# A decoder of four gated layers, plain queries' stage: when the first keys are split, when the next columns are loaded, and when the maxima begin

## The chip, the cores and the metric

The kernel runs on one core of one Trainium2 chip. The metric is the device time of one execution in microseconds (us). A core has five engines that run beside each other and meet at semaphores: TensorE (PE in the profile, its weight loads PEld), VectorE (DVE), ScalarE (ACT), GpSimd (POOL) and SyncE (SP). SP does no arithmetic here: it issues the transfers, which the 16 DMA engines carry out.

## The reference, cut to what matters

Four layers, each an attention over a context and a feed-forward part, update `x` (16 batches of 56 rows, 256 wide). The change lies in layer 1, whose attention reads a long context (1500 rows of 64 per batch):

```python
q_big = jnp.einsum('bshk,hkq->bshq', q_hk, w_kc_q)
kv_rope = kv_c * cos[None] + _rotate_half(kv_c) * sin[None]
q_r = jnp.einsum('bshq,hqr->bhsr', q_big, W_qr)
k_r = jnp.einsum('bld,hdr->bhlr', kv_rope, W_kr)
scores = jnp.einsum('bhsr,bhlr->bhsl', q_r, k_r)
attn = jax.nn.softmax(scores, axis=-1)
ctx_c = jnp.einsum('bhsl,bld->bhsd', attn, kv_rope)
```

The kernel folds the query weights with `W_kr`, so that one projection of `x` gives queries that are multiplied directly with the rotated context, `kv_rope`. That rotated context serves as keys (channels on the partitions, "columns" in the kernel) and as values ("rows").

## The kernel before, in words

Each layer is a row of stages. A stage is one block in which every engine has a program of its own, written out by hand in order; the next block starts on all engines only when all five have come to the end of theirs. The stage of the change is `queries_plain` (line 1276), the one after it `latent_attention` (line 1642).

For the scores, the kernel uses keys in three forms, each in a buffer of its own, two batches (a pair, `p`) together: the whole keys (for the row maxima), and a high and a low part (for the exact scores). `first` is an object of `LatentFirst`, whose small methods do the work on them:

- `rope_keys(p)` on POOL: three products (L1116) and three sums (L1121) turn the loaded columns `rawT` into rotated keys, in place. It waits until six transfers of that pair have landed.
- `differ_keys(p)` on POOL (L1133): the keys from column 250 on are replaced by differences of neighbours.
- `whole_keys` (L1166) and `high_keys` (L1171, L1172) on ACT: rounded copies of the keys.
- `low_keys` on POOL (L1139, L1140): what the high part left out. It waits for `high_keys`. Once it is done, nobody reads `rawT` any more.
- `store_whole`, `store_high`, `store_low` on SP (L1069), two transfers each: they copy each half of the partitions to the other half.
- `load_columns(b)` on SP (L1063), three transfers each: the columns of batch `b`. They overwrite `rawT` and so wait for `low_keys`.
- `high_queries` on ACT (L1014), `low_queries` on POOL (L1018), `store_edges` on SP (L1026, two small transfers): the same splitting for the queries of batch 0; the edges are 64 columns that each half of the partitions needs from the other.
- `rope_rows` on POOL (L1148, L1153, L1157): the values of batch 0.

In the stage, PE projects the queries in 16 steps `n` (L1335, four matrix passes each) and ACT copies each result out (L1369). From step 11 on, PE puts scores for the maxima behind each step (L1344, 21 of them, 4 behind steps 11 to 14 and 5 behind step 15), and DVE reduces each to a maximum per row (L1384). Score 18 and those after it read the edges. ACT makes the whole keys behind step 0, the high queries behind step 7 and the high keys behind step 8. POOL's last work in the stage is `rope_keys` of pair 1, whose columns SP loads in this same stage.

The next stage begins with 12 matrix passes on PE that only keep it busy (L220), the transposed maxima (L1785), and the scores of batch 0.

Of the kernel before, what the change touches and what calls it, by code (L numbers as in the profile page):

```python
# [28 lines left out]
HP = NH // 2  # L29
# [871 lines left out]
def wait_from(eng, sem, value):  # L901

    if not (isinstance(value, int) and value <= 0):
        eng.wait_ge(sem, value)


def latent_outputs(a, norm):

    return dict(ps=norm.turned, folded=a.sem("folded"), taken=a.sem("folded_taken"))


def out_weights_tensor(pe, f, wkv, wo):

    for j in range(HP):
        out_weight_tensor(pe, f, wkv, wo, j)
# [11 lines left out]
def out_weights_scalar(act, f, fold):  # L927
    for j in range(HP):
        out_weight_scalar(act, f, fold, j)
# [346 lines left out]
def queries_plain(nc, g, d, q, fold, w, first):  # L1276


    with ExitStack() as ctx:
        a = Alloc(nc, ctx, "q1", g.arena)  # L1280
        wkv, wo, aw = w.wkv, w.wo, w.a_out
        norm = Norm(nc, a, g, moments=True)
        f = latent_outputs(a, norm)
        first.place()
        ps_z = a.ps("ps_z", [128, 2, 512])
        ps_y = a.ps("ps_y", [128, 2, 512])
        ps_q = a.ps("ps_q", [128, 2, 512])
        rest = PlainFold(a, w, range(HP // 2, HP), ps_z, ps_y, ps_q)
        q_done, q_taken = a.sem("q_done"), a.sem("q_taken")
        w.folding.close()  # L1290
        first.place_queries()
        first.maxima_made = True
        MAX, QTL = NH * S * 3 // 128, NH * S // 128
        parts = a.sb("parts", [128, 3, QTL])
        max_bank = lambda x: (norm.turned, ps_z, ps_y)[x % 6 // 2][:, x % 2, 0:first.THIRD]
        with nc.Block() as block:

            @block.sync
            def _(sp):
                sp.wait_ge(rest.a_done, HP // 2)  # L1300
                first.load_mask(sp)
                first.store_whole(sp, 0)
                first.store_edges(sp, 0)
                first.store_high(sp, 0)
                first.store_low(sp, 0)
                first.load_columns(sp, 2)
                first.load_columns(sp, 3)

            @block.gpsimd
            def _(pool):  # L1310
                pool.wait_ge(norm.xn_ready, NT)
                first.rope_keys(pool, 0)
                first.differ_keys(pool, 0)
                first.fill(pool)
                pool.wait_ge(rest.a_done, HP // 2)
                first.empty_queries(pool, norm)
                first.low_queries(pool, q, 0)
                first.low_keys(pool, 0)
                first.rope_rows(pool, 0)
                first.rope_keys(pool, 1)  # L1320

            @block.tensor
            def _(pe):
                for n in range(rest.steps):
                    rest.tensor_step(pe, n)
                norm.tensor(pe)
                pe.wait_ge(norm.xnT_ready, NT)
                out_weights_tensor(pe, f, wkv, wo)
                pe.wait_ge(rest.a_ready, HP // 2)
                def queries(n):  # L1330
                    h, j = n // HP, n % HP
                    if n >= 2:
                        pe.wait_ge(q_taken, n - 1)
                    for c in range(CC):
                        last = pe.matmul(ps_q[:, n % 2, 0:HALF], aw[:, j, c, :, :], g.xnT[:, c, h * HALF:(h + 1) * HALF],  # L1335
                                         start=(c == 0), stop=(c == CC - 1))
                    last.then_inc(q_done, 1)

                def score_for_max(x):
                    r, j, m = first.max_unit(x)  # L1340
                    if x == 18:
                        first.edges_here(pe, 0)
                    wait_from(pe, first.max_ready, x - 5)
                    pe.matmul(max_bank(x), first.max_queries(0, r, j), first.of_row(first.WHOLE, 0, r)[:, first.part(m)],  # L1344
                              start=True, stop=True, tile_position=(64 * r, 0)).then_inc(first.max_scores, 1)

                x = 0
                for n in range(2 * HP):
                    queries(n)
                    if n == 2 * HP - 5:  # L1350
                        pe.wait_ge(f["taken"], HP)
                        first.whole_here(pe, 0)
                        pe.wait_ge(first.qh_ready, 1)
                    for _ in range(0 if n < 2 * HP - 5 else 4 if n < 2 * HP - 1 else 5):
                        score_for_max(x)
                        x += 1

            @block.scalar
            def _(act):
                for n in range(rest.steps):  # L1360
                    rest.scalar_step(act, n)
                    if n == 2:
                        norm.root(act)
                norm.scalar_tiles(act)
                out_weights_scalar(act, f, fold)
                for n in range(2 * HP):
                    h, j = n // HP, n % HP
                    act.wait_ge(q_done, n + 1)
                    act.copy(q[:, j, h * HALF:(h + 1) * HALF], ps_q[:, n % 2, 0:HALF]).then_inc(q_taken, 1)  # L1369
                    if n == HP - 1:  # L1370
                        act.wait_ge(q_taken, HP)
                        first.high_queries(act, q, 0)
                    if n == 0:
                        first.whole_keys(act, 0)
                    if n == HP:
                        first.high_keys(act, 0)

            @block.vector
            def _(dve):
                norm.vector(dve)  # L1380
                for x in range(MAX):
                    dve.wait_ge(first.max_scores, x + 1)
                    r, j, m = first.max_unit(x)
                    dve.tensor_reduce(parts[:, m, j:j + 1], max_bank(x), X, ALU.max).then_inc(first.max_ready, 1)  # L1384
                dve.wait_ge(first.max_ready, MAX)
                dve.wait_ge(first.empty, 2)
                dve.tensor_reduce(first.mx[:, 0, 0:QTL], parts[:, :, :].rearrange("p m j -> p j m"), X, ALU.max).then_inc(first.maxima_ready, 1)
# [1556 lines left out]
def program(nc, d, out):  # L2944
    USED.clear()
    with ExitStack() as ctx:
# [14 lines left out]
        with ExitStack() as latent:  # L2961
# [16 lines left out]
            w.ctx.close()  # L2978

            w = latent_layer(nc, g, d, 1, queries_plain, later, TernaryWeights, first, magnitudes=g.magnitudes[:, :])  # L2980
            clear_semaphores(nc)

# [83 lines left out]
```

## Time and profile before

| | before |
|---|---|
| median of 3 runs | 1523.68 us |
| the three runs | 1523.68, 1518.54, 1523.92 us |
| the profiled execution | 1518.28 us |
| its span | 1516.5 us |
| outside the span | 1.8 us |
| PE busy (share of the span) | 1420.9 us (94%) |
| DVE busy | 875.5 us (58%) |
| ACT busy | 675.4 us (45%) |
| POOL busy | 664.1 us (44%) |
| mean granted clock of PE | 0.982 of full speed |

All times in the views are counted in us from the start of the span. A busy share is a mean over the whole program; the stage of the change takes from about 107 to 168.5 us, so the shares above say little about it. A row of a timeline gives the start, the length and the engine, then the line, the operation, what is written and read, and how often; in square brackets stands the idle time ahead of it and what ended that.

### The profile page before, as it was taken

Reading aid. Unit: us, or ns where it says so; the run is one execution under the profiler, and the core shown is the slowest. Engines: PE = TensorE matmul, PEld = TensorE weight load, DVE = VectorE, ACT = ScalarE, POOL = GpSimd, SP = SyncE. Lnnn points to the kernel's source line nnn. Section 1 sums busy time; section 2 is a strip of 40 time slices with the busy share of each in tenths; the row PEclk is TensorE's granted clock in tenths of the full one; section 3 lists DMA queues with packets and bytes.
Section 4 is the critical chain, followed back from the end, with each engine's and each line's share of the span. In section 5 each row is a group of like instructions: output and inputs, shape, how many; then the busy total and the mean of one; then the engine's idle time right before and its main releaser. Section 6 shows DMA issues by size and latency. Waiting matters only on the chain. (4 is left out here: it accounts for less than half of the span.)

```text
span 1516.5 us, 41451 instructions
## 1 busy us (share of the span) xinstructions
PE 1420.9 (94%) x18048; PEld 1095.8 (72%) x18060; DVE 875.5 (58%) x1634; ACT 675.4 (45%) x1005; POOL 664.1 (44%) x480
## 2 busy tenths in 40 slices
PE   7899599999999999889998999999999999888998
PEld 4584488888888877667665788888888779755566
DVE  6852476767667626876556656566666253486112
ACT  4544355555455443643113555554554434355221
POOL 1206574657557200642966746575572026221101
PEclk9999899999999999999998999999999999999999
DMA  7243245435553112206041453245420030073202
GB/s 174 84 113 81 74 115 121 102 76 120 115 128 80 31 49 73 103 16 163 13 102 47 105 125 83 67 109 122 109 68 26 17 114 0 27 288 106 86 25 67
DMA packets 56868, 133.64 MB, mean 88 GB/s; under 512 B 17276, under 2 KB 34236, under 8 KB 55952
## 3 DMA queue, kind: packets, MB, share of 16 engines
q1 hardware_dynamic: 55920, 129.15, 32.6%
q8 instruction: 144, 2.36, 0.7%
q0 software_dynamic: 768, 1.84, 0.4%
q14 instruction: 36, 0.29, 0.1%
HBM read 87.54 MB, written 5.51 MB: 61 GB/s over the span
## 5 line engine op out<-in xcount | busy, mean ns | idle before, releaser
L1899 DVE TENSOR_REDUCE latent_parts<-latent_psW 128x1 f32<-128x500 f32 x630 | 386.1, 672 | 204.0 <-PE latent_psW L1769 203.9
L1876 ACT ACTIVATE latent_w<-latent_psS 125x896 f32<-125x896 f32 x384 | 339.6, 917 | 323.6 <-PE latent_psS L1808 178.7
L1819 PEld LDWEIGHTS latent_psO<-latent_val,latent_w 125*64 125x64 f32 x10752 | 323.8, 138 | 29.7 <-issue 15.6
L1819 PE MATMUL latent_psO<-latent_val,latent_w 125*64 125x65 f32 x10752 | 341.2, 223 | 0.0
L1797 PE MATMUL latent_psS<-latent_qh,latent_keys 64*125 64x448 f32 x768 | 190.8, 430 | 10.3 <-ACT latent_w L1876 7.2
L1116 POOL TENSOR_TENSOR latent_rawT<-latent_rawT,latent_ropeT 128x1000 f32<-128x1000 f32 x48 | 110.3, 2325 | 138.0 <-DMA latent_rawT<-in_ctx_cols 104.3
L1769 PE MATMUL latent_psW<-latent_keys,latent_qh 64*128 64x500 f32 x630 | 164.7, 413 | 2.0
L1803 PE MATMUL latent_psS<-latent_ql,latent_keys 64*125 64x448 f32 x768 | 161.2, 364 | 0.0
L1800 PE MATMUL latent_psS<-latent_qh,latent_keys 64*125 64x448 f32 x768 | 161.1, 364 | 0.0
L1797 PEld LDWEIGHTS latent_psS<-latent_qh,latent_keys 64*125 64x125 f32 x768 | 79.4, 182 | 64.7 <-ACT latent_w L1876 55.5
L1018 POOL TENSOR_TENSOR latent_ql<-latent_q,latent_qh 128x448 fp32r<-128x448 f32 x32 | 36.6, 1144 | 165.0 <-PE latent_psS L1803 157.2
L1769 PEld LDWEIGHTS latent_psW<-latent_keys,latent_qh 64*128 64x128 f32 x630 | 84.5, 185 | 33.1 <-DVE latent_parts L1899 12.7
L1803 PEld LDWEIGHTS latent_psS<-latent_ql,latent_keys 64*125 64x125 f32 x768 | 88.9, 183 | 8.0 <-issue 0.4
L1800 PEld LDWEIGHTS latent_psS<-latent_qh,latent_keys 64*125 64x125 f32 x768 | 89.0, 184 | 3.1
L1619 POOL TENSOR_TENSOR q_u_roped<-q_u_roped 128x448 f32<-128x448 f32 x48 | 54.1, 1148 | 56.2 <-DVE q_u_roped L1609 55.9
L1609 DVE TENSOR_TENSOR q_u_roped<-q_ps_g,q_rope 128x448 f32<-128x448 f32 x96 | 53.2, 618 | 43.2 <-PE q_ps_g L1534 21.7
L1148 POOL TENSOR_TENSOR latent_turned_half<-latent_raw,latent_rope 125x384 f32<-125x384 f32 x64 | 63.4, 1012 | 3.8 <-DMA latent_raw<-in_ctx 3.8
L1916 DVE TENSOR_TENSOR latent_qM<-latent_psW,latent_mask 32x512 fp32r<-32x512 f32 x64 | 43.5, 680 | 33.9 <-PE latent_psW L1785 32.9
L1157 POOL TENSOR_TENSOR latent_val<-latent_raw,latent_turned_half 125x768 f32<-125x768 f32 x32 | 58.9, 1840 | 5.8 <-PE latent_psO L1819 1.8
L1153 POOL TENSOR_TENSOR latent_raw<-latent_raw,latent_rope 125x768 f32<-125x768 f32 x32 | 58.8, 1837 | 2.4
L1983 PE MATMUL out_ps<-latent_fold,latent_q 128*112 128x256 f32 x256 | 57.4, 380 | 1.8 <-PEq L1705 1.8
L1121 POOL TENSOR_TENSOR latent_rawT<-latent_rawT 128x500 f32<-128x500 f32 x48 | 58.8, 1253 | 0.0
(438 smaller groups left out, 2328.4 us busy)
## 6 DMA issues: line engine op xcount, KB each, us to landing
latent_keys<-latent_keys SPq DMA_DIRECT2D x96, 375.0 KB, 5.0
latent_rawT<-in_ctx_cols SPq DMA_DIRECT2D x32, 375.0 KB, 7.0
latent_rawT<-in_ctx_cols SPq DMA_DIRECT2D x64, 187.5 KB, 7.0
latent_raw<-in_ctx SPq DMA_DIRECT2D x32, 375.0 KB
experts_wgu<-in_L_gu SPq DMA_DIRECT2D x8, 1024.0 KB, 14.9
ffn_wdn<-in_L_dn SPq DMA_DIRECT2D x8, 512.0 KB, 8.5
latent_lanes<-in_L_lanes SPq DMA_DIRECT2D x32, 96.0 KB, 3.2
latent_ropeT<-in_rope_kT SPq DMA_DIRECT2D x4, 750.0 KB, 10.3
```

The source lines that it names most:

```text
L1116: pool.tensor_tensor(x[:, :, at], x[:, :, at], self.ropeT[:, :, at], ALU.mult).then_inc(self.product, 1)
L1121: pool.tensor_tensor(x[:, 0, at], x[:, 0, at], x[:, 1, at], ALU.add).then_inc(self.keys_roped, 1)
L1148: last = pool.tensor_tensor(self.turned_half[:, :, lo:lo + 32], self.raw[b % 2][:, :, hi:hi + 32], self.rope[:, 1, :, lo:lo + 32], ALU.mult)
L1153: pool.tensor_tensor(self.raw[b % 2][:, :, :], self.raw[b % 2][:, :, :], self.rope[:, 0, :, :], ALU.mult).then_inc(self.roped, 1)
L1157: pool.tensor_tensor(self.val[b % 2][:, :, 0:DC], self.raw[b % 2][:, :, :], self.turned_half[:, :, :], ALU.add).then_inc(self.val_ready, 1)
L1769: pe.matmul(psW[:, x % 3, 0:THIRD], n.max_queries(b, r, j), n.of_row(n.WHOLE, b, r)[:, n.part(m)], start=True, stop=True, tile_position=(6 ...
L1797: pe.matmul(to(r), n.of_row(n.HIGH, b, r)[:, at], rows(n.own(b), r), start=opens, stop=False, tile_position=(64 * r, 0), skip_group_check= ...
L1800: pe.matmul(to(r), n.of_row(n.LOW, b, r)[:, at], rows(n.own(b), r), start=False, stop=False, tile_position=(64 * r, 0), skip_group_check=True)
L1803: last = pe.matmul(to(r), n.of_row(n.HIGH, b, r)[:, at], rows(ql[b % 2], r), start=False, stop=not opens, tile_position=(64 * r, 0), skip_ ...
L1819: last = pe.matmul(sums[r:r + 64, c, :], w[t % ROUND][:, queries_of(c, r):queries_of(c, r) + 64], val[b % 2][:, t, :], start=(t == 0 and c ...
L1876: act.activation(w[t % ROUND][:, :].rearrange("p (h n) -> p h n", h=2), psS[0:KP, t % 2, :, 0:GH], ACT.Exp).then_inc(exp_done, 1)
L1899: dve.tensor_reduce(parts[:, m, j:j + 1], psW[:, x % 3, 0:THIRD], X, ALU.max).then_inc(max_ready, 1)
```

## The change

Nothing is computed otherwise; four pieces of work are put at other places in their engines' orders. On SP, the edges' store goes behind the loads of the next columns. On POOL, `low_keys` goes ahead of `low_queries`. On PE, the maxima's scores start behind step 10 and not 11, with 4 behind steps 10 to 12 and 3 behind steps 13 to 15 (21 as before). On ACT, `high_keys` goes from behind step 8 to behind step 2.

```diff
                 first.store_whole(sp, 0)
-                first.store_edges(sp, 0)
                 first.store_high(sp, 0)
                 first.store_low(sp, 0)
                 first.load_columns(sp, 2)
                 first.load_columns(sp, 3)
+                first.store_edges(sp, 0)
...
                 first.empty_queries(pool, norm)
+                first.low_keys(pool, 0)
                 first.low_queries(pool, q, 0)
-                first.low_keys(pool, 0)
                 first.rope_rows(pool, 0)
                 first.rope_keys(pool, 1)
...
-                    if n == 2 * HP - 5:
+                    if n == 2 * HP - 6:
                         pe.wait_ge(f["taken"], HP)
                         first.whole_here(pe, 0)
                         pe.wait_ge(first.qh_ready, 1)
-                    for _ in range(0 if n < 2 * HP - 5 else 4 if n < 2 * HP - 1 else 5):
+                    for _ in range(0 if n < 2 * HP - 6 else 4 if n < 2 * HP - 3 else 3):
                         score_for_max(x)
...
-                    if n == HP:
+                    if n == 2:
                         first.high_keys(act, 0)
```

`HP` is 8, so `2 * HP - 6` is step 10.

## Rows read from the trace of the kernel before

**Rows 1.** Stretches: length, busy time by engine, granted clock, DMA share, GB/s.

```profile
154.00:160.00 6.00, 0.00 (x0) 0.00 (x0) 2.46 (x5) 0.00 (x0) 2.52 (x2) 0.82 0.35 69
160.00:168.50 8.50, 0.00 (x0) 0.00 (x0) 0.00 (x0) 0.00 (x0) 7.84 (x5) 0.50 0.00 0
168.50:171.50 3.00, 2.95 (x13) 2.66 (x13) 0.06 (x1) 1.85 (x2) 1.78 (x3) 0.50 0.28 64
```

**Rows 2.** Timeline of POOL: start, length, engine, line, operation.

```profile
130.45 0.52 POOL L1006 MEMSET latent_qM<- 128x512 f32 x1
138.70 1.13 POOL L1018 TENSOR_TENSOR latent_ql<-latent_q,latent_qh 128x448 fp32r<-128x448 f32 x1 [7.72 <-ACT latent_qh L1014]
140.97 0.71 POOL L1139 TENSOR_TENSOR latent_keys<-latent_rawT,latent_keys 128x250 fp32r<-128x250 f32 x1 [1.15 <-ACT latent_keys L1172]
141.65 2.84 POOL L1140 TENSOR_TENSOR latent_keys<-latent_rawT,latent_keys 128x1250 fp32r<-128x1250 f32 x1
...
148.38 1.81 POOL L1157 TENSOR_TENSOR latent_val<-latent_raw,latent_turned_half 125x768 f32<-125x768 f32 x1
157.48 6.78 POOL L1116 TENSOR_TENSOR latent_rawT<-latent_rawT,latent_ropeT 128x1000 f32<-128x1000 f32 x3 [7.29 <-DMA latent_rawT<-in_ctx_cols]
164.22 3.62 POOL L1121 TENSOR_TENSOR latent_rawT<-latent_rawT 128x500 f32<-128x500 f32 x3
168.51 0.52 POOL L1737 MEMSET latent_qM<- 128x512 f32 x1 [0.67 <-POOLq L1296]
```

**Rows 3.** Timeline of SP: transfers issued, the length is that of the issuing.

```profile
128.88 1.16 SPq L1069 DMA_DIRECT2D latent_keys<-latent_keys  x2
...
140.92 4.69 SPq L1069 DMA_DIRECT2D latent_keys<-latent_keys  x4
145.66 4.88 SPq L1063 DMA_DIRECT2D latent_rawT<-in_ctx_cols  x6
```

**Rows 4.** Timeline of ACT.

```profile
129.91 0.53 ACT L1369 COPY latent_q<-q_ps_q 128x448 f32<-128x448 f32 x1 [0.62 <-PE q_ps_q L1335]
...
138.93 0.53 ACT L1369 COPY latent_q<-q_ps_q 128x448 f32<-128x448 f32 x1 [0.38 <-PE q_ps_q L1335]
...
139.66 1.24 ACT L1172 CAST latent_keys<-latent_rawT 128x1250 fp32r<-128x1250 f32 x1
140.80 0.54 ACT L1369 COPY latent_q<-q_ps_q 128x448 f32<-128x448 f32 x1
```

**Rows 5.** Timeline of all engines, PE and DVE at the maxima.

```profile
143.33 0.50 PE L1344 MATMUL q_ln_turned<-latent_keys,latent_qh 64*128 64x500 f32 x2
...
143.86 1.26 DVE L1384 TENSOR_REDUCE q_parts<-q_ln_turned 128x1 f32<-128x500 f32 x2 [27.00 <-PE q_ln_turned L1344]
...
145.68 0.49 PE L1344 MATMUL q_ps_y<-latent_keys,latent_qh 64*128 64x500 f32 x2
...
153.29 0.38 PE L1344 MATMUL q_ps_z<-latent_keys,latent_qh 64*128 64x500 f32 x1
...
156.32 0.18 DVE L1387 TENSOR_REDUCE latent_mx<-q_parts 128x7 f32<-128x21 f32 x1
```

**Rows 6.** Stretches of 2 us in which the stage's transfers run.

```profile
132.00:134.00 2.00, 2.00 (x7) 1.07 (x6) 0.00 (x0) 0.53 (x1) 0.00 (x0) 1.00 0.63 183
...
142.00:144.00 2.00, 2.00 (x9) 0.70 (x7) 0.14 (x1) 1.01 (x2) 2.00 (x1) 1.00 0.97 192
...
154.00:156.00 2.00, 0.00 (x0) 0.00 (x0) 2.00 (x4) 0.00 (x0) 0.00 (x0) 1.00 1.01 201
```

**Rows 7.** Line 1026, the edges' stores, from issue to landing, 100 to 240 us.

```profile
DMA to landing us min/median/max: 1.7/4.4/9.2
```

**Rows 8.** Timeline of POOL in the next stage, the same products beside DVE's reductions.

```profile
210.81 6.90 POOL L1116 TENSOR_TENSOR latent_rawT<-latent_rawT,latent_ropeT 128x1000 f32<-128x1000 f32 x3 [8.59 <-DMA latent_rawT<-in_ctx_cols]
```

**Rows 9.** Timeline of PE, twelve passes that keep it busy, after a long gap and amid work.

```profile
168.55 2.90 PE L220 MATMUL latent_psO<-all_ident 128*128 128x128 f32 x12 [14.88 <-PEq L1296]
...
674.38 1.50 PE L220 MATMUL ffn_ps_t<-all_ident 128*128 128x128 f32 x12
```

## The prediction

> **What bounds the kernel now.** I read the page first. Its busy shares make PE the engine of the whole program, but they are means over stages, and its chain of work that ended last lies wholly in the last feed-forward part, behind many blocks. So neither view says what this stage waits for; I went to the stretches of the stage and then engine by engine through the timeline. The reader is to see in [rows 1] that for the last 14.5 us of the stage PE does nothing, that ACT does nothing, that DVE stops early in the first of the two stretches, and that POOL alone works. [rows 5] date this: PE's last score ends at 153.29 + 0.38 = 153.67 and DVE's last reduction at 156.50. [rows 2] show POOL waiting 7.29 us for the columns of the next pair, starting on them at 157.48, ending at 164.22 + 3.62 = 167.84, and the next stage opening at 168.51. The columns were late because they were issued late [rows 3]: SP issues them at 145.66, behind the low part's store, which waits for POOL's low keys (140.97 to 144.49), which waited 1.15 us for ACT's high keys, which stand behind step 8 [rows 2, 4]. The end of the stage is thus a chain ACT, POOL, SP, transfer, POOL, and this is the chain that the change pulls forward.
>
> **ACT.** The copy of step 2 starts at 129.91 and that of step 8 at 138.93 [rows 4]: 9.02 us apart, six steps of 1.50. The high keys follow step 8's copy and end at 139.66 + 1.24 = 140.90; behind step 2 they would end at 131.88. The differences that they read are done earlier, since POOL is already past its memsets by 130.97 [rows 2]. Their 1.5 us push the copy of step 3 back, as they push that of step 9 now: that one starts at 140.80, 0.4 late (138.93 + 1.50 = 140.43). PE needs the bank only two steps on, 1.5 us after, and the copy of 0.54 fits. Cost 0; without that cover it would be at most the 0.4 us, on PE, which does not end the stage.
>
> **POOL.** It is free at 130.97 and idle until 138.70 [rows 2]. The two low-key instructions (3.52 us from 140.97 to 144.49) start 0.07 after the high keys, at 131.95, and end at 135.47, inside that idle time. The low queries keep their place at 138.70 to 139.83, since they wait for the high queries, which do not move. The values then take the 144.49 to 150.19 of now at 139.9 to 145.6. No work is added, and POOL is free well ahead of the columns.
>
> **SP and the transfers.** Every issue past the whole keys' store moves. The high store goes out at 131.95 (before: 140.92), the low store at 135.5, the six column loads from 145.66 - 9.02 = 136.64 to 141.5, and the two edge stores behind them, their wait (about 138.6) being long over. By issue alone the columns would be usable at 157.48 - 9.02 = 148.46. But the queue carries bytes too. High, low and columns are 4 x 375 KB + 1500 KB = 3.07 MB and took from about 142 to 156, 14 us at some 219 GB/s, with [rows 6] at 192 near the start and 201 at the end. The whole keys' store (0.77 MB) runs from about 130 and fills 0.63 of the stretch 132 to 134, so ends at about 133.3 [rows 6]. The high store, whose data would start at 131.95 + 1.1 = 133.0, meets its last 0.3 us. From there the queue is never empty, so I add 0.3: columns at 148.8.
>
> **POOL again.** Products and sums take 10.36 us (157.48 to 167.84). They now run beside DVE's reductions. The same three products beside reductions took 6.90 in place of 6.78 [rows 8], so I add 0.12: the end is at 148.8 + 10.5 = 159.3. The same 0.67 to the next stage gives 159.9. Against 168.51 that is 8.6 us.
>
> **PE and DVE.** They must not be later than 159.3. The first scores go out one step earlier, at 143.33 - 1.50 = 141.83; the whole keys are there by about 134 and the high queries by 138.6. A step with four scores takes 145.68 - 143.33 = 2.35 [rows 5]; one with three takes 1.50 (no scores) to 2.35, and I take 2.25 since the row with four is the nearest. The groups start at 141.8, 144.2, 146.5, 148.9, 151.1 and 153.4, the last score ends at 154.1 (154.4 at the most), 0.4 later than before, as the scores are cut into six groups and not five. DVE needs (156.32 - 143.86) / 21 = 0.59 per maximum, and now has three and not five left after the last group opens: 153.4 + 0.5 + 3 x 0.59 + 0.2 = 155.9, against 156.5. Neither ends the stage, so the earlier maxima bring nothing by themselves: POOL is next late by over 3 us. Alone, without the moved keys, this edit would be worth 0.
>
> **The edges, the added risk.** Score 18 is the first of the last group, at 153.4. Behind it on PE stand two more scores and the end of the block, and DVE waits for these. The edges are issued at 141.5 to 142.7, or 2 us later when the queue pushes back, behind 1.5 MB of columns. Landing takes 1.7 to 9.2 us in this trace [rows 7]: 143.2 at the least and 153.9 at the most. I take 149, just behind the columns. At the upper end 0.5 us of PE is lost, which POOL hides. The row's longest value belongs to stores behind other transfers, which is what one would fear here. The Trainium skill states, in "DMA: Bandwidth & Descriptors", section "Queues, rings and completion order", that each DMA engine takes descriptors in ring order; by that rule the edges can't overtake the columns, and the sum would stay as it is, since the columns come 4.6 us ahead of score 18.
>
> **The clock.** PE stands still from 153.67 to 168.55 and its granted clock is 0.82 on the mean of 154 to 160 and 0.50 thereafter [rows 1], that is 1.2 of 2.4 GHz. So 0.82 x 6 = t + (6 - t) / 2 gives a fall at 157.8. The twelve passes that open the next stage then take 2.90, against 1.50 at the full clock [rows 9], and the transposed maxima stand behind them. With the change PE rests only from 154.1 to 159.9, 5.8 us, longer than the 4.1 after which it fell here. I take the same fall, and 0 for this term; the bounds are a gain of 1.4 (it doesn't fall) and a loss of about 1.4 (it comes back that much later). The skill's page "TensorE: Matmul & The Clock Gate", Part 1, says that idleness throttles the array and that its monitor runs free of the program, so that the moment varies; by it the sum could be off by either bound.
>
> **The sum.** 9.0 (six steps) - 0.3 (queue) - 0.1 (products beside reductions) = 8.6 us, made against the profiled execution: 1518.28 - 8.6 = 1509.7. That execution and one run (1518.54) lie 5 us below the other two runs (1523.68 and 1523.92), the median among them. The forecast from the median is 1515.1. As I can't tell on which of the two levels the changed kernel's median falls, I take the mean of the four executions, 1521.1, less 8.6: 1512.5. Behind this stage all is shifted alike: the next one starts from a block boundary, and its transfers, POOL work and scores are timed from there.
>
> **The rivals.** (a) The clock is kept: gain 8.6 + 1.4 = 10.0, time 1511.1. For it: the rest is 9 us shorter. Against: it still outlasts the 4.1 us. (b) The transfers bind: were the queue to carry the 3.84 MB at 186 GB/s, near the slow ends of [rows 6], it would need 20.6 us from 130, the columns be usable at 151.9 with the same 1.4 behind the last byte, and the gain be 5.5; 1515.6. Against: the same order of transfers went at 219. (c) The shift is swallowed later, by work in the attention that was waiting for something not tied to this stage's end: gain 0 to 3, about 1520. Against: the blocks. (d) Slower than before: the edges, now last in SP's order, hold up score 18. It costs nothing while they land before about 156.9 (POOL's end at 159.3 less the 2.4 us of PE and DVE behind score 18), takes the gain back microsecond by microsecond, and makes the kernel slower from about 165.5 on, 22 us behind their issue; at 30 us it would cost 8, 1529. Against: 9.2 is the longest seen. (e) That the change doesn't move the chain: only if the low keys had another late input; [rows 2] name ACT alone.
>
> **How the numbers follow.** Forecast 0.72, (a) 0.08, (b) 0.10, (c) 0.06, (d) 0.03, (e) 0.01. About 0.5%, 7.6 us, is what a measurement of this kernel can tell from no change, and the forecast clears it by 1 us only, with levels 5 us apart; so it counts as faster in three of four cases: 0.54, with (a) 0.07 and (b) 0.02 together 0.63. Slower 0.03, the rest 0.34. The range takes 1509.7 - 2.7 (a kept clock and a little more, lower level) as its low end, 1507, and 1523.8 - 5.0 (rival b, upper level) as its high end, 1519.
>
> **What would show it.** In the changed kernel's timeline: low keys at about 132 on POOL; column loads issued from 136.6; POOL's products from about 148.8, not 157.5; PE's last score at 154.1; next stage at 159.9; an idle gap of PE of about 5.8 us. Wrong would be: columns usable after 150 (the queue), PE idle ahead of score 18 (the edges), the twelve passes well below 2.9 us (the clock), or a next stage that opens 8.6 us earlier while the whole execution gains less than 7.

## The result, and the profile after

The changed kernel takes 1511.2 us (median of 6 runs, 1509.21 to 1514.11) against 1520.94 us for the kernel before (6 runs, 1518.54 to 1523.92). The ratio is 0.9934, with a 95% interval of 0.9917 to 0.995: 10 us or 0.66% faster, give or take 0.17%. The profiled execution took 1509.21 us, with a span of 1507.3, where before had 1518.28 and 1516.5.

Two executions differ by a few us in stages that no edit touches (this stage's first product on POOL starts at 115.94 here and at 116.94 before, and between 115.3 and 119.6 in all the profiles of this document), so all lengths below are counted from that product, the first instruction of POOL in the stage. Here are POOL's rows of the kernel before from which they are counted, and then those of the changed kernel:

```profile
116.94 6.83 POOL L1116 TENSOR_TENSOR latent_rawT<-latent_rawT,latent_ropeT 128x1000 f32<-128x1000 f32 x3 [33.61 <-DVE all_xn L280]
```

Changed kernel, timelines of POOL and of SP (start, length, engine, line, operation, idle time ahead and its end):

```profile
115.94 6.83 POOL L1116 TENSOR_TENSOR latent_rawT<-latent_rawT,latent_ropeT 128x1000 f32<-128x1000 f32 x3 [33.62 <-DVE all_xn L280]
...
131.02 0.71 POOL L1139 TENSOR_TENSOR latent_keys<-latent_rawT,latent_keys 128x250 fp32r<-128x250 f32 x1 [1.04 <-issue]
131.69 2.83 POOL L1140 TENSOR_TENSOR latent_keys<-latent_rawT,latent_keys 128x1250 fp32r<-128x1250 f32 x1
137.64 1.13 POOL L1018 TENSOR_TENSOR latent_ql<-latent_q,latent_qh 128x448 fp32r<-128x448 f32 x1 [3.12 <-ACT latent_qh L1014]
...
142.67 1.82 POOL L1157 TENSOR_TENSOR latent_val<-latent_raw,latent_turned_half 125x768 f32<-125x768 f32 x1
147.84 6.82 POOL L1116 TENSOR_TENSOR latent_rawT<-latent_rawT,latent_ropeT 128x1000 f32<-128x1000 f32 x3 [3.35 <-DMA latent_rawT<-in_ctx_cols]
154.62 3.62 POOL L1121 TENSOR_TENSOR latent_rawT<-latent_rawT 128x500 f32<-128x500 f32 x3
158.90 0.52 POOL L1737 MEMSET latent_qM<- 128x512 f32 x1 [0.67 <-POOLq L1296]
...
127.89 7.76 SPq L1069 DMA_DIRECT2D latent_keys<-latent_keys  x6
135.69 4.89 SPq L1063 DMA_DIRECT2D latent_rawT<-in_ctx_cols  x6
140.63 1.13 SPq L1026 DMA_DIRECT2D latent_qh<-latent_qh  x2
```

The reader is to see that the end of the stage is that of [rows 2] with one gap shortened. Before, the stage lasted 168.51 - 116.94 = 51.57 us; now it lasts 158.90 - 115.94 = 42.96, which is 8.61 less. POOL's wait for the columns fell from 7.29 to 3.35, and the work that it had put ahead of that wait moved into the idle time ahead of the low queries (7.72 before, 3.12 left). The end is still POOL's: its sums end at 158.24 and the next block opens.

Changed kernel, PE, DVE and ACT at the end of the stage and at the start of the next, and two stretches with the clock (their last three columns are granted clock, DMA share, GB/s):

```profile
150.24 0.49 PE L1344 MATMUL q_ps_z<-latent_keys,latent_qh 64*128 64x500 f32 x1
152.58 0.50 PE L1344 MATMUL q_ln_turned<-latent_keys,latent_qh 64*128 64x500 f32 x2
152.91 0.39 PE L1344 MATMUL q_ps_z<-latent_keys,latent_qh 64*128 64x500 f32 x1
155.00 0.18 DVE L1387 TENSOR_REDUCE latent_mx<-q_parts 128x7 f32<-128x21 f32 x1
158.59 2.90 PE L220 MATMUL latent_psO<-all_ident 128*128 128x128 f32 x12 [5.28 <-PEq L1296]
163.77 3.01 ACT L1876 ACTIVATE latent_w<-latent_psS 125x896 f32<-125x896 f32 x3 [3.35 <-PE latent_psS L1808]
...
157.00:158.00 1.00, 0.00 (x0) 0.00 (x0) 0.00 (x0) 0.00 (x0) 1.00 (x2) 0.50 0.00 0
162.00:163.00 1.00, 1.00 (x6) 0.45 (x4) 0.97 (x2) 0.00 (x0) 0.00 (x0) 0.50 0.58 164
163.00:164.00 1.00, 0.87 (x10) 0.71 (x9) 0.20 (x2) 0.23 (x1) 0.00 (x0) 0.84 0.33 116
```

PE's last score ends at 153.30 and DVE's last reduction at 155.18, both over 3 us ahead of POOL. PE is idle for 5.28 us where it was 14.88 [rows 9]; the clock fell all the same, and the twelve passes took 2.90 as before.

### The profile page after: what moved, and what is told of

Same layout as the page of the kernel before. It is cut to its first block and busy times, and to the rows that moved or that the text cites. A ratio compares the mean times of both kernels' runs of the same rounds, so it can differ in the third digit from the quotient of the medians.

```text
span 1507.3 us, 41450 instructions
## 1 busy us (share of the span) xinstructions
PE 1422.1 (94%) x18048; PEld 1095.9 (73%) x18060; DVE 876.4 (58%) x1634; ACT 675.7 (45%) x1005; POOL 664.1 (44%) x480
```

## The experiments

Eleven kernels ran. A stage's length is counted from POOL's first product to POOL's first instruction in the next block: 51.57 before, 42.96 in the changed kernel.

**Key work moved, SP's order kept.** Kernel before, with the edits on ACT and POOL only:

```diff
-                    if n == HP:
+                    if n == 2:
                         first.high_keys(act, 0)
...
+                first.low_keys(pool, 0)
                 first.low_queries(pool, q, 0)
-                first.low_keys(pool, 0)
```

> The kernel before, with the high keys behind step 2 and the low keys ahead of the low queries, but the edges' store still ahead of the high store on SP and the maxima as before. Theory (the chain ACT, POOL, SP, transfer, POOL sets the stage's end, and SP's order is part of it): the low keys are ready 9.0 us earlier, yet SP stands at the edges until the high queries are there, 9.9 us behind its issue of the whole keys; then 1.1 for the edges, 1.1 high, 1.1 low, so the columns are issued 3.7 us earlier than before and the stage is 3.7 us shorter; whole kernel about 1517 where before has 1521. Rival (the moved key work alone is what counts, SP's order is indifferent): 8.6 us shorter. Rival (the queue's bytes bind): the columns are issued 3.7 earlier but land less than 3 earlier.

Its SP and POOL rows:

```profile
115.92 6.83 POOL L1116 TENSOR_TENSOR latent_rawT<-latent_rawT,latent_ropeT 128x1000 f32<-128x1000 f32 x3 [33.61 <-DVE all_xn L280]
...
155.27 6.78 POOL L1116 TENSOR_TENSOR latent_rawT<-latent_rawT,latent_ropeT 128x1000 f32<-128x1000 f32 x3 [10.81 <-DMA latent_rawT<-in_ctx_cols]
166.30 0.52 POOL L1737 MEMSET latent_qM<- 128x512 f32 x1 [0.67 <-POOLq L1296]
...
137.57 1.10 SPq L1026 DMA_DIRECT2D latent_qh<-latent_qh  x2
138.72 4.12 SPq L1069 DMA_DIRECT2D latent_keys<-latent_keys  x4
142.88 5.14 SPq L1063 DMA_DIRECT2D latent_rawT<-in_ctx_cols  x6
```

The stage takes 50.38, only 1.19 less than before, and the kernel 0.9967 of before (0.9952 to 0.9982). My 3.7 was wrong and so was the first rival's 8.6; the second rival, that the bytes bind, held in its cause, though not in the 3.7 that it kept for the issue. Counted from the first product, the columns were issued at 26.96 against 28.72 before, 1.76 earlier, since four key stores without a wait between them took SP 4.12 us and not the 2.2 that two pairs of 1.1 would; they could be used 1.19 earlier. What does agree is the high store: it goes out 22.80 behind the first product against 23.98, 1.18 earlier. From the issue of the high store to POOL's product it is 16.55 here and 157.48 - 140.92 = 16.56 before. In between lie the same 3.07 MB. So the low keys' readiness doesn't time the columns: the bytes from the high store on do.

The kernel as a whole gained more than its stage: the medians are 1518.27 and 1523.62 us, 5.35 apart, of which the stage explains 1.19. The rest goes with PE's granted clock over the whole program, which differs between executions of one and the same kernel: before took 1516.68 us at a mean of 0.983 and 1523.62 at 0.979, this kernel 1512.76 at 0.985 and 1520.66 at 0.979. At the same mean, 0.981, before has 1518.4 and this kernel 1518.75. No run shows why this kernel met the higher clock more often, so what an edit is worth is read below from the stage, and the whole kernel's ratio only as its confirmation to some us.

**Without the edit on PE.** The change with the maxima as before (`n == 2 * HP - 5`, 4 and 5 scores):

> The whole change without its edit on PE: maxima from step 11 on, as before. Theory (PE and DVE don't set the end, POOL does): PE's last score 9 us behind the columns' old place but still ahead of POOL's end, DVE's last reduction at 1.5 us more than in the changed kernel, stage as short as in the changed kernel (8.6 us below before, to 0.2), ratio to before 0.994. Rival (the earlier maxima carry a part of the gain): stage longer than in the changed kernel by up to 1.5 us.

```profile
117.26 6.82 POOL L1116 TENSOR_TENSOR latent_rawT<-latent_rawT,latent_ropeT 128x1000 f32<-128x1000 f32 x3 [33.63 <-DVE all_xn L280]
...
160.07 0.52 POOL L1737 MEMSET latent_qM<- 128x512 f32 x1 [0.67 <-POOLq L1296]
```

POOL's first product starts at 117.26 and the next block on POOL at 160.07: 42.81 against 42.96. DVE's last reduction of the stage ends at 156.85, which is 39.59 behind the first product, where the changed kernel has 39.24 and POOL's end lies beyond 42. The kernel takes 1511.32 us, 0.992 of before (0.9899 to 0.9941). The earlier maxima carry nothing of the gain. DVE lost 0.35 us by their absence, where I had expected 1.5.

**The edit on PE alone.**

```diff
-                    if n == 2 * HP - 5:
+                    if n == 2 * HP - 6:
...
-                    for _ in range(0 if n < 2 * HP - 5 else 4 if n < 2 * HP - 1 else 5):
+                    for _ in range(0 if n < 2 * HP - 6 else 4 if n < 2 * HP - 3 else 3):
```

> The kernel before with the edit on PE alone: maxima from step 10 on. Theory: DVE ends 1.3 to 1.5 us earlier, the stage is as long as before (51.6 us from POOL's first product to POOL's first instruction of the next stage), time within the runs of before. Rival (PE and DVE hold the stage's end): stage 1.3 us or more shorter.

```profile
119.64 6.83 POOL L1116 TENSOR_TENSOR latent_rawT<-latent_rawT,latent_ropeT 128x1000 f32<-128x1000 f32 x3 [33.62 <-DVE all_xn L280]
...
171.14 0.53 POOL L1737 MEMSET latent_qM<- 128x512 f32 x1 [0.67 <-POOLq L1296]
```

The stage takes 171.14 - 119.64 = 51.50, as before to 0.1; one run of 1524.12 us, among those of before. DVE's end moved by 0.3 us (39.24 against 39.56 behind the first product), not by the 1.3 to 1.5 that I expected.

**The edges alone behind the columns.**

```diff
-                first.store_edges(sp, 0)
                 first.store_high(sp, 0)
                 first.store_low(sp, 0)
                 first.load_columns(sp, 2)
                 first.load_columns(sp, 3)
+                first.store_edges(sp, 0)
```

> The kernel before with the edges' store behind the column loads, nothing else. It puts the edges where score 18 can feel them: they are issued at about 150.5 of before's clock, behind 1.5 MB of columns that land until 156. Theory (a ring is served in order, so the edges can't overtake): they land at about 157 to 158, PE stands ahead of score 18 (152.8 before) for about 4 us or more, DVE ends at about 160, and the stage is still as long as before (51.6), as POOL ends at 167.8. Rival (small transfers slip past large ones): edges land within 2 to 3 us, PE waits less than 1 us.

Its rows: SP's issue of the edges, DVE's gap ahead of the last maxima, POOL's product, and the edges' time from issue to landing:

```profile
149.81 1.13 SPq L1026 DMA_DIRECT2D latent_qh<-latent_qh  x2
...
157.91 1.26 DVE L1384 TENSOR_REDUCE q_parts<-q_ln_turned 128x1 f32<-128x500 f32 x2 [4.13 <-PE q_ln_turned L1344]
...
156.82 6.78 POOL L1116 TENSOR_TENSOR latent_rawT<-latent_rawT,latent_ropeT 128x1000 f32<-128x1000 f32 x3 [7.37 <-DMA latent_rawT<-in_ctx_cols]
...
DMA to landing us min/median/max: 6.7/6.8/6.9
```

This shows rival (d) of the prediction as a mechanism. The edges, 16 KB each, landed 6.7 to 6.9 us behind their issue, at about 157, just behind the columns; PE stood 4.62 us ahead of score 18, and DVE 4.13 us. POOL hid it: the stage took 167.85 - 116.17 = 51.68, and the one run 1523.48 us, among those of before. The changed kernel's own edges took 6.9 to 7.2 us, from 140.63, and so were there by 149, 4 us ahead of score 18 at 152.58. The Trainium skill states ("DMA: Bandwidth & Descriptors", section "Queues, rings and completion order") that each DMA engine takes its descriptors in ring order, and both traces agree with it. The same section says that completion need not follow the order of issue, so the prediction's "can't overtake" is more than that rule gives; in these two traces the edges did land behind the columns.

**Columns ahead of the low keys' store.** Changed kernel with

```diff
                 first.store_high(sp, 0)
-                first.store_low(sp, 0)
                 first.load_columns(sp, 2)
                 first.load_columns(sp, 3)
+                first.store_low(sp, 0)
                 first.store_edges(sp, 0)
```

> The changed kernel with the column loads ahead of the low keys' store on SP: mask, whole, high, columns, low, edges. Theory (the queue and POOL's end still bound): the columns are issued 1.1 us earlier and no longer stand behind 0.77 MB of low keys, 3.5 us at 219 GB/s, so they could be used about 3.5 us earlier; POOL is busy with the values until 144.5 of the changed kernel's clock, 3.3 us ahead of where its products start now; the stage ends 3.3 us earlier, POOL and DVE (155.2) then end together; whole kernel 3 us faster than the changed one, about 0.992 of before. Rival (the columns' 11.8 us from issue to use is their own, not the low keys'): 1.1 us shorter only.

```profile
115.63 6.83 POOL L1116 TENSOR_TENSOR latent_rawT<-latent_rawT,latent_ropeT 128x1000 f32<-128x1000 f32 x3 [33.62 <-DVE all_xn L280]
...
144.13 6.84 POOL L1116 TENSOR_TENSOR latent_rawT<-latent_rawT,latent_ropeT 128x1000 f32<-128x1000 f32 x3
...
155.50 0.52 POOL L1737 MEMSET latent_qM<- 128x512 f32 x1 [0.93 <-POOLq L1296]
...
134.23 3.21 SPq L1063 DMA_DIRECT2D latent_rawT<-in_ctx_cols  x6
137.48 1.13 SPq L1069 DMA_DIRECT2D latent_keys<-latent_keys  x2
...
154.68 0.18 DVE L1387 TENSOR_REDUCE latent_mx<-q_parts 128x7 f32<-128x21 f32 x1
```

With 0.77 MB taken out of the columns' way, POOL's wait for them is gone (no idle time stands in the product's row), and the stage takes 39.87, 3.09 less than in the changed kernel. This confirms the reading of the first experiment from the other side. The columns' loads went out only 1.2 us earlier (18.60 behind the first product against 19.75), so the rival, by which the stage would be 1.1 us shorter, is excluded. The kernel takes 1509.37 us, 0.9916 of before (0.9897 to 0.9935). POOL's sums end at 154.57, now 0.3 us ahead of DVE's last reduction, 154.86: DVE is the next bound of the stage.

**PE kept busy through the gap.** Changed kernel with

```diff
+                pe.wait_ge(q_taken, 2 * HP)
+                keep_busy(pe, g, ps_q[:, 0, 0:128], 16)
```

behind the last score (16 calls are 32 passes).

> The changed kernel with 32 more passes on PE behind the last score, 4 us at full clock, which write an accumulator that nobody reads. They fill the gap of 5.3 us in which PE stands still at the stage's end. Theory (the clock's fall costs the next stage 1.4 us, since the twelve passes stand ahead of the transposed maxima): the clock stays, the twelve passes take 1.5 and not 2.9 us, the first exponential of the next stage comes 1.4 us earlier behind the stage's start (5.2 now). Rival (something else, such as the table load or the masks, opens that stage): exponential less than 0.5 earlier.

```profile
161.64 1.57 PE L220 MATMUL latent_psO<-all_ident 128*128 128x128 f32 x12 [1.43 <-PEq L1296]
...
165.38 3.02 ACT L1878 ACTIVATE latent_w<-latent_psS 125x896 f32<-125x896 f32 x3 [1.91 <-PE latent_psS L1810]
```

The clock stayed at 1.00, the twelve passes took 1.57 us and not 2.90, and the first exponential came 165.38 - 161.64 = 3.74 us behind the first of them, against 163.77 - 158.59 = 5.18. So the clock's fall costs 1.44 us, as expected. Yet the whole took 1549.23 us, 38 more than the changed kernel. Two rows of PE in that kernel's attention:

```profile
202.62 0.68 PE L1821 MATMUL latent_psO<-latent_val,latent_w 125*64 125x65 f32 x15 [2.35 <-issue]
...
255.92 0.57 PE L1821 MATMUL latent_psO<-latent_val,latent_w 125*64 125x65 f32 x11 [3.08 <-issue]
```

Each says that PE stood for 2 to 3 us and that nothing in the profile released it. There are six such gaps in layer 1's attention, at 202.62, 255.92, 308.23, 361.24, 413.23 and 464.85, and six more of 1.52 to 2.43 us in layer 2's. Together they are 28.7 of the 38 us. The changed kernel has none over 1 us in either. Three more kernels ask why.

**Half the passes; the passes without the later twelve; the passes in the kernel before.** The first has 8 in place of 16 above; the second has the 16, and drops the line `keep_busy(pe, g, psO[:, 0:128], 6)` of the attention; the third puts the 16 into the kernel before.

> The changed kernel with 16 passes behind the last score, half of those whose kernel took 1549 us. That kernel had its clock and its early exponential, but a gap of 2.2 to 3.2 us on PE once in every 52 us of the attention, ended by nothing that the profile shows. Theory (it is the number of PE's instructions ahead of the attention that shifts where the gaps fall): half the shift brings no gaps or gaps at another place of the loop; time 1508 to 1512 or clearly above 1520. Rival (the filled idle time, heat or current brings them): gaps of about half the size, time about 1530.

> The changed kernel with 32 passes behind the last score and without the twelve at the attention's start. The clock is as in the kernel with 32 passes, PE's instructions ahead of the attention's loop are 24 fewer. Theory (the number of instructions decides): the gaps differ from that kernel's in size or place, or are gone; with them gone the first exponential comes 2.5 us behind the stage's start and the time is 1506 to 1509. Rival (the filled idle time decides): the same gaps, 1546 or so.

> The kernel before with the same 32 passes behind its last score. PE then still idles 10 us ahead of the next stage, so the clock falls as in before, and the stage's end is POOL's. Theory (the number of instructions decides): the same gaps of 2 to 3 us every 52 us as in the changed kernel with 32 passes, time 1555 to 1560. Rival (the kept clock brings them): no gaps, 1520 to 1524.

The first gap in each, in the same order:

```profile
201.48 0.47 PE L1799 MATMUL latent_psS<-latent_qh,latent_keys 64*125 64x448 f32 x1 [2.67 <-issue]
```

```profile
198.40 0.33 PE L1821 MATMUL latent_psO<-latent_val,latent_w 125*64 125x65 f32 x3 [2.85 <-issue]
```

```profile
210.25 0.68 PE L1821 MATMUL latent_psO<-latent_val,latent_w 125*64 125x65 f32 x15 [2.28 <-issue]
```

PE's row at the next block's start, in the third:

```profile
167.45 2.90 PE L220 MATMUL latent_psO<-all_ident 128*128 128x128 f32 x12 [11.04 <-PEq L1296]
```

The third kernel excludes the clock. There PE idles for 11.04 us ahead of the next block, the clock is down, and the twelve passes take 2.90 as in before; still its gaps are those of the kernel with 32 passes (2.28, 3.01, 3.18, 2.83, 2.51, 2.12 against 2.35, 3.08, 3.20, 2.79, 2.57, 2.15, before the same instructions), and it takes 1553.96 us, some 30 more than before. The second excludes the filled time: its 32 passes fill the same time, yet its gaps are others and fewer. What all four kernels with gaps share is more instructions on PE ahead of the attention's loop: 65 with the 32 passes (64 passes and weight loads, and a wait), 33 with 16 passes, 65 - 24 = 41 in the second. With fewer added, the gaps sit elsewhere: with 8 calls four over 1 us in layer 1's attention, 2.67 down to 1.52 (1527.53 us), which is near the 1530 that its rival asked for, so that the time alone would not have decided; with 16 calls and without the twelve passes, five, 2.85 down to 1.31 (1521.27 us).

In every case they come some 50 to 53 us apart. An attention of 394 us holds 16 batches, so two batches take 49.2 us, and a gap makes up the rest. Two batches are a pair, for which the key stores and column loads run once. The profile's DMA view names no releaser, but it has a queue called "instruction", whose transfers of 16 KB each (56 of them from 160 to 560 us in the changed kernel) can be dated by asking for stretches of 0.5 us. The one of 253.0 to 253.5 us in the kernel with 32 passes:

```profile
q8 instruction: 1, 0.02, 16.8%
```

Most of them come 3.5 to 9.5 us apart. Once per pair, where its stores and loads fill the DMA engines at about 200 GB/s, the next one comes only 10 to 12 us behind the one ahead, as that queue's transfers thin out; this is so in the kernels before and changed too. Fifteen gaps were dated (all six of layer 1 with 32 passes, the first three in each of the other kernels): each ends 2.2 to 3.4 us behind the start of such a late transfer. So the gaps fit a PE that has run out of instructions while their transfer stood behind the pair's bytes, and whether it has run out depends on where in its program it then stands. The Trainium skill says in "Runtime: NRT & Kernel Launch", section "Instruction fetch mechanics", that engines fetch instructions by blocks of 16 KiB (256 of them) over a DMA queue, and calls the cost of crossing such a block mostly hidden; by these traces it is hidden in the kernels before and changed and not in the four with added passes. That it is the fetch is an inference: no run moves the instruction transfer alone.

**Without the twelve passes.** Changed kernel without that line, in both attentions:

```diff
-                keep_busy(pe, g, psO[:, 0:128], 6)
```

> The changed kernel without the twelve passes at the start of the attention, in layers 1 and 2. Theory: the transposed maxima come 2.7 us earlier, the first exponential about 2.5 us earlier; the clock, which the passes only begin to bring back (it returned 4.7 us behind their start), comes back later by as much as the real work is sparser, which costs 1 us or less. Rival (the clock's return is what the passes buy): the first exponentials come earlier, but the twelfth is not earlier than now.

```profile
159.30 0.37 PE L1785 MATMUL latent_psW<-all_ident,latent_mx 128*32 128x128 f32 x1 [5.28 <-PEq L1296]
...
161.99 0.92 ACT L1875 ACTIVATE latent_w<-latent_psS 125x896 f32<-125x896 f32 x1 [0.86 <-PE latent_psS L1808]
```

The transposed maxima start at 159.30 in place of some 2.7 us later, the first exponential at 161.99, 2.7 us behind the start and not 5.2. The clock came back at about 164.3, 5.0 us behind the start, and the second exponential stood 0.99 us for PE's scores at half clock. POOL's low queries of batch 1, which wait for PE to finish batch 0's scores, mark what is left of the gain: 179.62 - 159.61 = 20.01 us behind the stage's end against 180.49 - 158.90 = 21.59, so 1.58. Theory and rival were each half right: 2.5 us at the front, 0.9 of it given back to the slow clock. One run of 1506.72 us.

**Both edits that paid.** Columns ahead of the low store, and no twelve passes:

> Columns ahead of the low keys' store, and without the twelve passes at the attention's start in layers 1 and 2: the two edits that shortened the profile by themselves (stage 3.1 us below the changed kernel; the start of batch 1 1.5 us earlier behind the stage's end). Theory (they add, less what the earlier return of the clock already gave the first, 0.6): 4.0 us below the changed kernel, 0.991 or a little less of before, provided that PE's stream of instructions meets no gaps. Rival (24 instructions less on PE move the gaps that 65 more brought): gaps of 2 to 3 us each on PE with nothing that the profile shows as their cause.

```profile
117.03 6.83 POOL L1116 TENSOR_TENSOR latent_rawT<-latent_rawT,latent_ropeT 128x1000 f32<-128x1000 f32 x3 [33.60 <-DVE all_xn L280]
...
156.94 0.53 POOL L1737 MEMSET latent_qM<- 128x512 f32 x1 [0.74 <-POOLq L1296]
...
176.53 1.15 POOL L1018 TENSOR_TENSOR latent_ql<-latent_q,latent_qh 128x448 fp32r<-128x448 f32 x1 [5.69 <-PE latent_psS L1803]
```

The stage takes 39.91 and batch 0's scores 19.59, so 3.05 and 2.00 us less than in the changed kernel; no gap over 1 us appears on PE inside the attentions, so the rival is excluded. I had expected 4.0 us below the changed kernel. The kernel takes 1504.6 us, 0.9883 of before (0.9862 to 0.9904), the best version here, beyond the changed kernel's 0.9934 by more than either interval.

## Why the prediction was right, and where its steps were not

The forecast was a gain of 8.6 us, 1512.5 us for the median and 0.63 for faster by over 0.5%. Measured were 8.61 us in this stage, 1511.2 us, and a ratio of 0.9934. The whole span shrank by 9.2: the 8.6, 1.0 that had already been there when POOL began its first product, and 0.4 lost again behind the stage, in stages that the change doesn't touch. That the whole kernel's number came out within 1.3 us of the forecast is thus in part luck, as these stages alone differ by several us between executions.

Steps that held. The reading that POOL alone ends the stage and stands at the columns [rows 1, 2]. ACT: the high keys moved six steps, and the copy behind them went out at 130.78, 0.35 late, at no cost. POOL: low keys at 131.02, that is 132.0 in the clock of before. The products beside DVE's reductions took 6.82 for 6.78 where I had added 0.12 [rows 8]. The columns could be used at 31.90 behind the first product; 148.8 - 116.94 = 31.86 was forecast. That the earlier maxima are worth nothing was shown by taking them out and by making them alone.

**SP and the transfers** is the step whose number was right and whose cause was partly wrong. I took the 9.0 us from the chain high keys, low keys, issue of the columns, and added 0.3 for the queue. The first experiment shows that the low keys don't time the columns: what counts is when the high store starts the queue, 16.56 us ahead of POOL's product, because 1.54 MB of high and low keys stand ahead of the 1.54 MB of columns. In the changed kernel the high store moved by the same six steps as the low keys (it is issued 14.97 us behind the first product, and 23.98 before), so both readings gave 9.0, and only a kernel that moved one without the other could part them; that the wrong one gave the right number was luck. The 0.3 for the queue was well sized: from the high store's issue to POOL's product it is 16.93 here, 0.37 more than before, since the whole keys are still on their way. There my own expectation, 3.7 us by the issue, missed 1.19. It also follows that the move of the edges on SP was no side condition: with SP standing at the edges until the high queries are there, 7.4 of the 8.6 us are lost.

**PE and DVE**: a step with three scores took 152.58 - 150.24 = 2.34, the same as with four [rows 5], not 2.25. The last group then opened 36.64 behind the first product, where I had 153.4 - 116.94 = 36.5, and DVE ended at 39.24 against 39.0. One step of 1.5 earlier at the front is thus nearly used up by the sixth group at the back; DVE gained 0.3 us, not 0.6.

**The clock**: the fall came, as taken, and the twelve passes cost the same 2.90. It came back at about 163.3, 4.7 us behind the passes' start, where before it took 2.9; this cost less than 0.1 us at the first exponential (5.18 against 5.14 behind the passes' start). The bound of 1.4 for a kept clock measured 1.44. The Trainium skill says in "TensorE: Matmul & The Clock Gate", Part 1, that the moment of the rise varies by 0.5 us either way; these two rises agree that it varies, but lie 1.8 us apart.

**The rivals.** (a) didn't come; its price was right. (b) didn't: 31.90 us, not the 35 it asks for. It named the true mechanism all the same, since the bytes do time the columns; what spared the forecast is that they went at the rate of before. (c) didn't: the attention starts 10.0 us earlier and its successor 10.0 us earlier (552.7 against 562.7). (d) was shown in a kernel made for it, hidden by POOL, and is 4 us away in the changed one.

## What to carry to other kernels

When transfers follow each other without a pause in one queue, time a late one from the transfer that starts the busy stretch and from the bytes ahead of it, not from its own issue; then an order in which the needed bytes go first is worth as much as an earlier issue (3.1 us here for two exchanged lines). An end that one engine holds by 3 us makes an edit that shortens only the others worth nothing, and the way to see it is to make that edit alone. And an instruction that costs nothing where it stands can cost elsewhere: compare the idle time ended by nothing, before and after, whenever a long engine program changes its length.

## What the runs showed of the hardware that I had not expected

- PE can stand for 1.2 to 3.2 us with no releaser in the profile, once in some 52 us of a dense program, and this depends on how many instructions stand ahead of it in the program: 65 more brought about 38 us over the whole kernel (1549 against 1511), and 30 us in the kernel before (1554 against 1524). The kernels before and after happen to have none over 1 us in the attentions. The fifteen gaps that were dated end 2.2 to 3.4 us behind a transfer of the instruction queue that came late, behind a pair's stores and loads.
- SP's issuing slows while what it issued before is still on its way: four stores of 375 KB took 4.12 us to issue back to back (0.60, 0.60, 1.23 and 1.57 each), where two take 1.16 [rows 3].
- A gap of 2.2 us on PE (columns ahead of the low store) also ended in a fallen clock: it was 1.00 up to 156, 0.56 in 156 to 157, while the twelve passes ran (155.19 to 157.25, 2.06 us), 0.50 until 159, and back within 159 to 160. Shortening the gap from 5.3 to 2.2 us didn't keep the clock: it fell later, when the passes had begun, and came back some 4.3 us behind their start, where the changed kernel has 4.7.
